# A graph attention layer with routed experts: the inner v product with exchanged operands

**Profile.** One profiled execution on the slowest core, in us unless ns is written; L12 is line 12 of the kernel. 1 busy time (PEld: TensorE's weight loads), 2 busy tenths in 40 slices (PEclk: granted clock), 3 DMA queues, 4 the chain that ended last, 5 costly groups with the idle time before them and its releaser, 6 DMA issues.

```text
span 592.3 us, 11600 instructions
## 1 busy us (share of the span) xinstructions
PE 531.8 (90%) x4046; PEld 369.6 (62%) x4046; DVE 413.1 (70%) x936; ACT 266.7 (45%) x457; POOL 75.8 (13%) x84
## 2 busy tenths in 40 slices
PE   5887999999959888998998799897999999999974
PEld 5754566666635655655565456763888887788851
DVE  6689667676866667766667754896866765766785
ACT  3232222333428666766765411323455544645530
POOL 3800000000360000000000000140001010000591
PEclk8799999999979999999999979998999999999997
DMA  8897788888776876677578195268679878877822
GB/s 302 195 206 192 175 196 204 207 212 183 190 176 146 169 174 154 157 164 179 140 180 157 38 227 91 108 176 245 180 219 271 244 203 292 249 204 232 284 83 106
DMA packets 185455, 111.27 MB, mean 188 GB/s; under 512 B 127996, under 2 KB 171204, under 8 KB 185416
## 3 DMA queue, kind: packets, MB, share of 16 engines
q1 hardware_dynamic: 181920, 99.63, 67.1%
q0 software_dynamic: 2224, 8.06, 4.0%
q10 hardware_dynamic: 1272, 3.07, 1.5%
HBM read 73.72 MB, written 6.09 MB: 135 GB/s over the span
## 4 chain that ended last, share of the span: by engine, by line
PE 55%; DVE 13%; DMA 10%; issue 7%; SPq 5%; POOL 4%; ACT 4%; POOLq 0%; ACTq 0%; DVEq 0%
PE bank L688 24%; PE bank L1022 12%; PE bank L1036 6%; PE bank L713 4%; DMA w<-xn 4%; DVE xn L1412 3%; SPq L426 2%; DMA k<-k 2%; PE bank L667 2%; SPq L415 2%; ACT xn L1129 2%; DMA keyb<-normed_rows,tok 2%; PE bank L804 1%; PE bank L1084 1%; DMA expert_rows<-keyb 1%
## 5 line engine op out<-in xcount | busy, mean ns | idle before, releaser
L688 PE MATMUL bank<-xt_hi,w 128*128 128x384 f16 (+1 forms) x416 | 100.8, 323 | 3.5 <-DMA w<-kt_hi 2.0
L1022 PE MATMUL bank<-xn,w 128*128 128x240 f16 x800 | 101.7, 266 | 0.6 <-DVE kt_hi L1869 0.4
L1412 DVE SCALAR_TENSOR_TENSOR xn<-raw,xn 128x1024 f16<-128x1024 f32 x53 | 66.4, 1255 | 22.9 <-ACT xn L1129 22.6
L1022 PEld LDWEIGHTS bank<-xn,w 128*128 128x128 f16 x800 | 77.9, 98 | 5.8 <-DVE kt_hi L1869 0.9
L1251 ACT ACTIVATE w<-raw 128x1024 f16<-128x1024 f32 x45 | 47.1, 1053 | 50.5 <-PE bank L1022 30.6
L1655 DVE SCALAR_TENSOR_TENSOR w<-raw,w 128x1024 f16<-128x1024 f32 x45 | 54.8, 1222 | 20.7 <-ACT w L1251 20.0
L688 PE MATMUL bank<-xt_lo,w 128*128 128x384 f16 (+1 forms) x208 | 66.4, 322 | 0.0
L1129 ACT ACTIVATE xn<-raw 128x1024 f16<-128x1024 f32 x53 | 55.5, 1050 | 9.3 <-DMA w<-xn 9.3
L688 PEld LDWEIGHTS bank<-xt_hi,w 128*128 128x128 f16 x416 | 41.2, 102 | 28.7 <-DMA w<-kt_hi 2.4
L688 PE MATMUL bank<-qt_hi,w 128*128 128x384 f16 x128 | 37.7, 340 | 6.4 <-DVE keyb L1544 6.4
L1022 PE MATMUL bank<-negmask,w 128*128 128x240 f16 x160 | 42.5, 266 | 0.0
(11 more groups left out here) (264 smaller groups left out, 1040.9 us busy)
## 6 DMA issues: line engine op xcount, KB each, us to landing
raw<-in_L_ffn_w SPq DMA_DIRECT2D x62, 512.0 KB, 4.7
raw<-in_L_gnn_wq SPq DMA_DIRECT2D x8, 512.0 KB, 4.5
raw<-in_L_gnn_wk SPq DMA_DIRECT2D x8, 512.0 KB, 4.7
raw<-in_L_gnn_wv SPq DMA_DIRECT2D x8, 512.0 KB, 4.2
raw<-in_L_gnn_wiq SPq DMA_DIRECT2D x8, 512.0 KB, 4.2
raw<-in_L_gnn_wik SPq DMA_DIRECT2D x8, 512.0 KB, 4.1
raw<-in_L_gnn_wiv SPq DMA_DIRECT2D x8, 512.0 KB, 4.1
raw<-in_L_gnn_wo SPq DMA_DIRECT2D x8, 512.0 KB, 4.0
```

Of the source, the lines that this page charges most:

```text
L688: mm = pe.matmul(acc, w[wi][:, k, :], act[ai][:, k, :], start=(k == 0 and wi == 0 and ai == 0), stop=(k == KD - 1 and wi == 1))
L1022: mm = pe.matmul(bank[which][:, 0:CAP], w[wi][:, k, :], xe[ai][:, k, :], start=(k == 0 and wi == 0 and ai == 0), stop=(k == KD - 1 and wi ...
L1412: dve.scalar_tensor_tensor(out=nat[:, 1, :], in0=raw[k][:], scalar=W_SCALE, in1=nat[:, 0, :], op0=ALU.mult, op1=ALU.subtract).then_inc(w_l ...
```

**Old kernel.**

| | us |
|---|---|
| median of 3 runs | 594.02 |
| lowest and highest | 591.06, 598.01 |
| the profiled execution's own time | 594.08 |
| its span | 592.3 |
| TensorE busy | 531.8 (90%) |
| VectorE busy | 413.1 (70%) |
| ScalarE busy | 266.7 (45%) |
| GpSimd busy | 75.8 (13%) |

**Task.**

```python
def gnn(x, ...):                      # x: 384 tokens x 1024; 16 heads of 64
    q = x @ wq.T + bq;  k = x @ wk.T + bk;  v = x @ wv.T + bv
    q2 = heads(q @ wiq.T + biq)       # 16 x 384 x 64
    k2 = heads(k @ wik.T + bik)
    v2 = heads(v @ wiv.T + biv)       # the "inner v product" and its bias
    attn = softmax(q2 @ k2.T / 8 + mask)
    out = attn @ v2                   # back to 384 x 1024
    return out @ wo.T + bo
x = x + gnn(layernorm(x))
x = x + experts(layernorm(x))         # gate, top 2 of 4 usable experts, 1024 -> 704 -> 1024
```

**Modification.** The inner v product takes the outer v as the stationary operand and the weight as the moving one, so its result has tokens on the partitions: for each of three token tiles t and eight feature blocks k, three matmuls of 128 columns (group g of 24). ScalarE writes v2's high part straight from the accumulator and VectorE its low part; the turn of v with its f32 buffer is gone, and the turns of a phase are seven instead of eight. The bias of v2 is added when the attention's output is turned (each row of the attention's weights sums to one).

```diff
-            return ["V", "P4", "P5", "P0", "P1", "O", "P2", "P3"]
+            return ["P4", "P5", "P0", "P1", "O", "P2", "P3"]
...
         # TensorE
-            def value_turn(r, first):
-
-                c = turn_count(r, "V", first)
-                pe.wait_ge(yi_ready, 3 * r)
-                pe.wait_ge(t3_split, c - 1)
-                turn3(turn_bank("V", first, r), lambda j: yv[:, P * j:P * (j + 1)])
...
+            def value_product(acc, groups, last):
+
+                for g in groups:
+                    t, k = g // KD, g % KD
+                    cols = slice(P * t, P * (t + 1))
+                    for ai, wi in ((0, 0), (0, 1), (1, 0)):
+                        mm = pe.matmul(acc[:, cols], proj["v"][ai][:, k, cols], wb[2][wi][:, k, :],
+                                       start=(k == 0 and ai == 0 and wi == 0), stop=(k == KD - 1 and ai == 1))
+                if last:
+                    mm.then_inc(mm_done, 1)
...
-                    product(acc, wb[m], proj[n], range(0, 1), False)
-                    if m == 0 and att_on:
-                        value_turn(r, not tail)
+                    def part(a, b, last):
+                        if m == 2:
+                            value_product(acc, range(3 * a, 3 * b), last)
+                        else:
+                            product(acc, wb[m], proj[n], range(a, b), last)
+
+                    part(0, 1, False)
...
         # ScalarE
-            def value_part(r, par, first):
-                c = turn_count(r, "V", first)
-                act.wait_ge(t3_turned, c + 1)
-                act.activation(v2[par][0][:].rearrange("p t c -> p (t c)"), turn_bank("V", first, r)[:, 0:N],
-                               ACT.Copy).then_inc(t3_hi, 1)
+            def value_part(r, it, k6, i):
+
+                if isinstance(r, int) and r < 2:
+                    act.wait_ge(mm_done, 6 * it + (k6 + 1))
+                else:
+                    act.wait_ge(pv_done, 6 * r - 6)
+                    act.wait_ge(mm_done, 6 * it + (k6 + 1))
+                act.activation(v2[i][0][:].rearrange("p t c -> p (t c)"), acc_bank[k6 % 2][:, 0:N],
+                               ACT.Copy, scale=W_BACK).then_inc(v_hi, 1)
...
-                act.activation(ot[0][:, r - 2, :], turn_bank("O", False, r)[:, 0:N], ACT.Copy).then_inc(t3_hi, 1)
+                act.activation(ot[0][:, r - 2, :], turn_bank("O", False, r, par)[:, 0:N], ACT.Identity,
+                               bias=bias[:, 5, ds(r - 2, 1)]).then_inc(t3_hi, 1)
...
-                        yi_part(it, k6, bias[:, 5, ds(r, 1)], yv[:], W_BACK, True)
+                        value_part(r, it, k6, i)
...
         # VectorE
+            def value_part(r, i, k6):
+
+                dve.wait_ge(v_hi, r + 1)
+                dve.scalar_tensor_tensor(out=v2[i][1][:].rearrange("p t c -> p (t c)"), in0=acc_bank[k6 % 2][:, 0:N],
+                                         scalar=W_BACK, in1=v2[i][0][:].rearrange("p t c -> p (t c)"),
+                                         op0=ALU.mult, op1=ALU.subtract).then_inc(v_split, 1)
...
-                    if m == 0 and att_on:
-                        value_part(r, 1 - i, not tail)
...
+                    else:
+                        value_part(r, i, k6)
```

More of the change, by code:

```diff
@@ L93, in gnn_moe_kernel @@
         ybuf = [sb(f"y{b}", [P, N]) for b in range(2)]
-        yv = sb("yv", [P, N])
         bias = sb("bias", [P, 7, KD])
@@ L247, in gnn_moe_kernel @@
         yi_ready = sem("yi_ready")
+        v_hi = sem("v_hi")
+        v_split = sem("v_split")
         y_hi = sem("y_hi")
@@ L320, in c_base @@
         def c_base(r):
-            return C_LN + 5 + 8 * (r - 2)
+            return C_LN + 4 + 7 * (r - 2)
         C_OUT = c_base(9) + 3
@@ L333, in turn_order, with turn_bank @@
             if first:
-                return ["V", "P0", "P1", "P2", "P3"]
+                return ["P0", "P1", "P2", "P3"]
             if isinstance(r, int) and r == 9:
                 return ["P4", "P5", "O"]
-            return ["V", "P4", "P5", "P0", "P1", "O", "P2", "P3"]
-        def turn_bank(what, first, r=None):
-            return t3_bank[(turn_order(first, r).index(what) + (0 if first else 1)) % 2]
+            return ["P4", "P5", "P0", "P1", "O", "P2", "P3"]
+        def turn_bank(what, first, r, par):
+            return t3_bank[(turn_order(first, r).index(what) + (0 if first else 1 - par)) % 2]
         def f_w1(s):
@@ L789, in att_step @@
                     pe.wait_ge(t3_split, c - 1)
-                    turn3(turn_bank(f"P{kk}", first, r), lambda j: probs[kk % 3][:, P * j:P * (j + 1)])
+                    turn3(turn_bank(f"P{kk}", first, r, par), lambda j: probs[kk % 3][:, P * j:P * (j + 1)])
                 if (k < 3 and tail) or (k >= 3 and scores):
@@ L794, in att_step @@
                     hh = kk // 3
+                    if k == 3:
+                        pe.wait_ge(v_split, r)
                     if k == 0:
@@ L820, in output_turn @@
                 pe.wait_ge(t3_split, c - 1)
-                turn3(turn_bank("O", False, r), lambda j: att[tp][:, j, :])
+                turn3(turn_bank("O", False, r, 1 - tp), lambda j: att[tp][:, j, :])
+            def value_product(acc, groups, last):
[7 more added lines that the diff above has]
+                    mm.then_inc(mm_done, 1)
             def inner_phase(r, it, i, first, att_on, tail):
@@ L831, in inner_phase @@
                         pe.wait_ge(y_ready, U_INNER - 1 + m)
+                    elif m == 1:
+                        pe.wait_ge(v_split, r)
                     else:
-                        pe.wait_ge(yi_ready, 3 * r + (m - 1))
+                        pe.wait_ge(yi_ready, 2 * r + (m == 2))
                     pe.wait_ge(y_hi, 2 * r + (U_INNER + (m == 2)) if not (first and m == 0) else U_INNER - 1)
                     acc = acc_bank[(i + m) % 2][:, 0:N]
-                    product(acc, wb[m], proj[n], range(0, 1), False)
-                    if m == 0 and att_on:
-                        value_turn(r, not tail)
+                    def part(a, b, last):
[4 more added lines that the diff above has]
+                    part(0, 1, False)
                     if m == 2 and tail:
                         output_turn(r, i)
-                    product(acc, wb[m], proj[n], range(1, 3), False)
+                    part(1, 3, False)
                     if att_on:
                         att_step(r, 1 - i, 2 * m, True, tail, not tail)
-                    product(acc, wb[m], proj[n], range(3, 6), False)
+                    part(3, 6, False)
                     if att_on:
                         att_step(r, 1 - i, 2 * m + 1, True, tail, not tail)
-                    product(acc, wb[m], proj[n], range(6, KD), True)
+                    part(6, KD, True)
             inner_phase(0, 4, 0, True, False, False)
@@ L863, in _ @@
             w_ready(8, 1)
-            pe.wait_ge(yi_ready, U_OUT - U_INNER)
-            value_turn(8, False)
+            pe.wait_ge(yi_ready, 2 * KD)
+            pe.wait_ge(v_split, KD)
             for k in range(6):
@@ L1172, in att_step @@
                     act.activation(pt[kk % 2][0][:].rearrange("p t c -> p (t c)"),
-                                   turn_bank(f"P{kk}", first, r)[:, 0:N], ACT.Copy).then_inc(t3_hi, 1)
+                                   turn_bank(f"P{kk}", first, r, par)[:, 0:N], ACT.Copy).then_inc(t3_hi, 1)
                 if scores:
@@ L1178, in att_step, with output_part @@
                                    bias=negmax[:, k:k + 1], accum_out=rowsum[:, k:k + 1]).then_inc(prob_ready, 1)
-            def value_part(r, par, first):
-                c = turn_count(r, "V", first)
-                act.wait_ge(t3_turned, c + 1)
-                act.activation(v2[par][0][:].rearrange("p t c -> p (t c)"), turn_bank("V", first, r)[:, 0:N],
-                               ACT.Copy).then_inc(t3_hi, 1)
-            def output_part(r):
+            def value_part(r, it, k6, i):
[6 more added lines that the diff above has]
+                               ACT.Copy, scale=W_BACK).then_inc(v_hi, 1)
+            def output_part(r, par):
                 c = turn_count(r, "O", False)
                 act.wait_ge(t3_turned, c + 1)
-                act.activation(ot[0][:, r - 2, :], turn_bank("O", False, r)[:, 0:N], ACT.Copy).then_inc(t3_hi, 1)
+                act.activation(ot[0][:, r - 2, :], turn_bank("O", False, r, par)[:, 0:N], ACT.Identity,
+                               bias=bias[:, 5, ds(r - 2, 1)]).then_inc(t3_hi, 1)
             def yi_part(it, k, b, y, scale, own_wait):
@@ L1212, in inner_phase @@
                     if m == 2 and tail:
-                        output_part(r)
+                        output_part(r, 1 - i)
                     if att_on:
@@ L1234, in _ @@
             w_part(8, 2)
-            value_part(8, 1, False)
             for k in range(6):
                 if k == 4:
-                    output_part(8)
+                    output_part(8, 1)
```

(16 more changed lines are left out.)

**Estimate beforehand.** The prediction took the stacked-k transfer chain, 20.6 us per attention block, as the bound; of some 6 us removed from TensorE, 0 to 1.5 us would reach the end, giving 593 us, range 588 to 597.5 us.

**Effect.** Change in run time: +1.2%.

| | before | changed |
|---|---|---|
| median, us | 592.78 (6 runs) | 601.27 (6 runs) |
| lowest and highest, us | 591.06, 598.01 | 597.55, 602.28 |
| the profiled execution's span, us | 592.3 | 600.5 |

The ratio is 1.0115, with a 95% interval of 1.0077 to 1.0153: the kernel became slower by about 1%, and the time lies above the forecast range.

The account below looks back on a forecast made before the run.

Parts of the forecast that it names:

- the forecast range: Whole kernel: 588 to 597.5 us; faster by over 1% 0.18, within 1% 0.74, slower by over 1% 0.08.
- TensorE saves about 0.8 us a block and waits as much longer for the stacked k: Attention blocks: v transposes and their wait removed, 0.92 us each; first score product still waits for the unchanged k transfer.
- The exchanged product costs what the old one did: Inner v product, each block: 72 matmuls of 128 columns replace 24 of 384, giving back 0.1 to 0.2 us.
- The late bias on the output costs nothing: Turn of the attention's output: adding the bias there takes no further instruction.
- The named way to a slower kernel: Attention: wait before scores lowers TensorE's clock, about 1.5 us lost in each of eight blocks; slower by over 1%: 0.08.
- the gap at over 2 us: Attention, each block: TensorE's wait in front of the scores after the change, put at over 2 us.
- The named way to a faster kernel: Attention: less ScalarE work lets transfers land earlier, 0.8 us a block, 587 us; faster by over 1%: 0.18.
- The sum: Attention stage: of some 6 us removed from TensorE, 0 to 1.5 us reach the end, at the stage's edges.
- the forecast gain of about 1 us: Whole kernel: the part of TensorE's saving expected to reach the end, given as 0 to 1.5 us.

**Why the prediction was wrong.**

**The main cause.** The changed kernel is slower because its TensorE code is 360 instructions longer ahead of a branch taken at run time, in the experts' part, which the diff never touches. The code is loaded in packets of 16.5 KB, by the Trainium skill's count 256 instructions each (page "Runtime: NRT & Kernel Launch", section "Instruction fetch mechanics"). A border between two such blocks now comes close behind the branch's entry, after eight transposes and one matmul by the place of the gap, and the next block is not there in time: TensorE was idle for 3.19 us with nothing to wait for but "issue", and ran the eleven matmuls behind the gap at a granted clock of 0.50. The stretch with that entry, from the write-out of the normed rows to the gather of the second expert's rows, took 46.51 us in place of 40.57, 5.9 of the 8.2 us between the two profiled executions.

The proof uses instructions put in a branch that is never taken, which only move the code behind them. With 152 of them, which put the border back to where it had stood, the changed kernel took 595.17 us, ratio to the kernel before 1.0005 (0.9974 to 1.0036). With 104, as far as the change moves the border, the kernel before took 599.24 us, ratio 1.0083 (1.0042 to 1.0123), and showed the same gap, 2.79 us behind the same matmul; with 256, a whole block, it took 594.72 us, ratio 1.0008 (0.9985 to 1.0032), without a gap.

The same section of the Trainium skill says that a taken branch breaks sequential prefetch. The traces agree: a packet lies 2.9 to 3.1 us ahead of TensorE's first instruction in the branch, in which time it is idle, and a second idle time follows at a border close behind. That section of the Trainium skill also calls the crossing of a border "mostly hidden"; with the border this close behind the entry it cost 2.8 to 3.2 us of idle time.

**Step by step:**

- *TensorE saves about 0.8 us a block and waits as much longer for the stacked k, since nothing in front of that transfer has changed.* Right. The wait went from 0.86 to 1.73 us in the block whose rows were read and from 5.8 to 11.1 us over the stage, and eight blocks took 143.71 us after 143.79.
- *The exchanged product costs what the old one did (4.0 against 3.8 us a block).* Right: one short matmul took 57 ns in the new product, three of them 0.17 us, the time of one long one within 0.01 us.
- *The late bias on the output costs nothing.* Nothing in the traces contradicts it: the changed kernel with only its branch entry moved back has a ratio of 1.0005, whose interval bounds all direct effects of the change together at -0.3 to +0.4%.
- *The named way to a slower kernel, a lower clock in every block because of the longer wait (606 us).* It did not happen. The prediction has the gap at over 2 us, where its own 0.86 and 0.8 us make 1.7; it measured 1.73. From 180 to 300 us the granted clock was 1.00 in both kernels, though TensorE was busy for 104.88 us there and not for 107.64. The sign of this rival came true, by another cause.
- *The named way to a faster kernel, transfers that land earlier (587 us).* It did not happen either: the k transfers kept their period of 20.6 us.
- *The sum: 0 to 1.5 us reach the end, 593 us.* This is the step that failed. It added up only the stage in which the change acts, and took the rest of the kernel as fixed. The missing term was the growth of the code by 360 instructions and what it moves; it measured +0.8% in the kernel before by itself, and the changed kernel stood 1.15% above. The change alone, with the border back in its place, came to 595.17 us beside 594.56 us for the kernel before, inside the forecast range. Whether the forecast gain of about 1 us is there can't be told from these runs, as the interval reaches from -1.5 to +2.1 us.

**What stays open.** Of the 5.94 us in the stretch, 3.19 are the gap. The other 2.75 are slower execution beside it: 0.56 until TensorE enters the branch, 0.76 in the eight transposes, 0.99 in the twelve matmuls and 0.44 from the second eight transposes to the gather. Not all of it comes from the gap: the transposes also took 1.83 us in two kernels without one. The difference between 1.15% for the changed kernel and 0.83% for the kernel before with 104 instructions added is within their intervals, and no cause is given for it. What starts the loading of the second block was not found.

**What to carry to other kernels.**

Before the trace is asked about the stage that a change touches, count how many static instructions it adds on each engine ahead of a branch or another jump: here 360 more, not one of them slow, cost about 1% through a border that came to lie close behind a branch's entry in another stage. Idle time put down to "issue" in the middle of a run of equal instructions was the mark of it, and some 100 to 150 instructions in a branch that is never taken are the test, and were the remedy here (152 brought the ratio from 1.0115 to 1.0005). And if a kernel is compared before and after an edit, a difference in a stretch that the edit does not touch deserves the same look before the edit itself is blamed.

**What the runs showed of the hardware.**

- A packet of 16.5 KB was on the instruction queue 2.9 to 3.1 us ahead of TensorE's first instruction in the branch, in all six kernels. With the next border eight transposes and one matmul behind the entry, by the place of the gap, the second load was exposed too, for 3.19 and 2.79 us; with 14 instructions more between them, in one run, it was not.
- 104 instructions added ahead of the entry had a ratio of 1.0083 and 256 had 1.0008; 360 + 152 = 512, in the changed kernel, had 1.0005. The added length does not matter here, the place in the block does.
- Behind the entry's idle time of 4.2 to 5.0 us TensorE ran the same eight transposes in 1.03, 1.53 or 1.83 us, at a granted clock of 1.00 (kernel before), 0.60 (256 added) and 0.50 (the four others). The second group of eight took 1.00 us in the kernels without a gap, 1.19 us with 104 instructions added and 1.44 us in the changed kernel, where the gap had come in between; the clock there was 0.82 and 0.64.
- Exchanging stationary and moving operand, so that one 384-column matmul becomes three of 128 columns with a weight load each, left TensorE's time for the product nearly unchanged at a granted clock of 1.00: 160 ns before against 3 x 57 = 171 ns.
